# Cross-attention on eight cores: the sums of tile 0 and tile 12 of the keys join the run sums

## The edit

Tile 0 (by an accumulating DMA of its 65 rows) and tile 12 (by an add on GpSimd) join the run sums in the heads 0 to 6, which leaves three blocks of products with ones a head, all in the batch behind slot 3 of the next head, the block of run 0 ahead of the last context tile. The last head keeps tile 0 and tile 12 as blocks of their own, at its end. The order of the adds changes, the context tiles are batched 3, 3, 3, 3, 1, and the division's rounding moves from slot 9 to slot 8, its low part on GpSimd directly behind the division.

```diff
--- before.py
+++ after.py
@@ -66,39 +66,43 @@
 KEY_ORDER = (NT - 1, *range(NT - 1))
 EXTRA_PAIRS = (1, 6, 11)
 assert NT + len(EXTRA_PAIRS) == PAIRS
-RUNS = ((1, 2, 5, 8), (3, 4, 6, 9), (7, 10, 11))
-SINGLES = (0, 12)
-BY_DMA = (5, 6, 8, 9)
-ADD_ORDER = ((0, 2), (1, 4), (0, 5), (1, 6), (0, 8), (1, 9), (2, 10), (2, 11))
+RUNS = ((1, 2, 0, 5, 8), (3, 4, 6, 9), (7, 10, 11, 12))
+BY_DMA = (0, 5, 6, 8, 9)
+ADD_ORDER = ((0, 2), (0, 0), (1, 4), (1, 6), (0, 5), (1, 9), (0, 8), (2, 10), (2, 11), (2, 12))
 ADDS = sum(t not in BY_DMA for _, t in ADD_ORDER)
 MOVES = [sum(t in BY_DMA for t in r) for r in RUNS]
-SUMMED = {t for r in RUNS for t in r}
-
-
-def added_up_to(tile):
-
-    run = next(j for j, r in enumerate(RUNS) if tile in r)
-    tile = max(tile, RUNS[run][1])
+
+
+LAST_ALONE = (0, 12)
+LAST_RUNS = tuple(tuple(t for t in r if t not in LAST_ALONE) for r in RUNS)
+LAST_ADD_ORDER = tuple(add for add in ADD_ORDER if add[1] not in LAST_ALONE)
+LAST_BLOCKS = ((None, 0), (None, 12), (0, None), (1, None), (2, None))
+
+
+def added_up_to(tile, last):
+
+    runs, order = (LAST_RUNS, LAST_ADD_ORDER) if last else (RUNS, ADD_ORDER)
+    run = next(j for j, r in enumerate(runs) if tile in r)
+    if tile == runs[run][0]:
+        tile = runs[run][1]
     if tile in BY_DMA:
-        return "moved", run, 16 * (1 + sum(t in BY_DMA for r, t in ADD_ORDER[:ADD_ORDER.index((run, tile))] if r == run))
-    return "added", run, 1 + sum(t not in BY_DMA for _, t in ADD_ORDER[:ADD_ORDER.index((run, tile))])
-
-
-CONTEXTS = {5: (0, 1, 2), 8: (3, 4, 5, 6), 10: (7, 8), NT: (9, 10, 11), NT + 3: (12,)}
-BLOCKS = {10: ((None, 0),), NT: ((0, None),), NT + 3: ((None, 12), (1, None), (2, None))}
+        return "moved", run, 16 * (1 + sum(t in BY_DMA for r, t in order[:order.index((run, tile))] if r == run))
+    return "added", run, 1 + sum(t not in BY_DMA for _, t in order[:order.index((run, tile))])
+
+
+CONTEXTS = {5: (0, 1, 2), 8: (3, 4, 5), 10: (6, 7, 8), NT: (9, 10, 11), NT + 3: (12,)}
+BLOCKS = {NT + 3: (0, 1, 2)}
 BATCH_SLOTS = {at % NT for at in (*CONTEXTS, *BLOCKS)}
-BLOCK_ORDER = [block for at in sorted(BLOCKS) for block in BLOCKS[at]]
-RUN_BLOCK = {run: i for i, (run, _) in enumerate(BLOCK_ORDER) if run is not None}
-SINGLE_BLOCK = {tile: i for i, (_, tile) in enumerate(BLOCK_ORDER) if tile is not None}
+BLOCK_ORDER = [run for at in sorted(BLOCKS) for run in BLOCKS[at]]
 NB = len(BLOCK_ORDER)
 assert [t for at in sorted(CONTEXTS) for t in CONTEXTS[at]] == list(range(NT))
-assert sorted([*SUMMED, *SINGLES]) == list(range(NT)) and sorted(SINGLE_BLOCK) == sorted(SINGLES)
-assert sorted(RUN_BLOCK) == list(range(len(RUNS)))
+assert sorted(t for r in RUNS for t in r) == list(range(NT)) and sorted(BLOCK_ORDER) == list(range(len(RUNS)))
+assert sorted([*LAST_ALONE, *(t for r in LAST_RUNS for t in r)]) == list(range(NT))
 
 COPY_SLOT = 3
 RECIP_SLOTS = (4, 5, 6)
-DIVIDE_BEHIND, LOW_BEHIND = 5, 9
-HIGH_SLOT = 9
+DIVIDE_BEHIND, LOW_BEHIND = 5, 5
+HIGH_SLOT = 8
 MAX_SLOTS = (8, 8, 10, 10)
 NSB = 3
 
@@ -288,7 +292,7 @@
 
         def summed(n, tile):
 
-            how, run, count = added_up_to(tile)
+            how, run, count = added_up_to(tile, n == NKV - 1)
             if how == "moved":
                 return moved[run], n * MOVES[run] * 16 + count
             return added, n * ADDS + count
@@ -439,15 +443,15 @@
                 add_values(i)
 
             def add_tile(n, j, tile):
-                run = RUNS[j]
-                i = run.index(tile)
+                run = (LAST_RUNS if n == NKV - 1 else RUNS)[j]
+                i, rows = run.index(tile), rows_of(KEY_ORDER[tile])
                 if i == 1 and n >= 1:
-                    pool.wait_ge(denom_done, (n - 1) * NB + RUN_BLOCK[j] + 1)
+                    pool.wait_ge(denom_done, (n - 1) * NB + BLOCK_ORDER.index(j) + 1)
                 pool.wait_ge(exp_done, exps(n, tile))
                 if i > 1:
                     pool.wait_ge(*summed(n, run[i - 1]))
                 if tile in BY_DMA:
-                    nc.gpsimd.dma_start(run_sum[:, j, :], probs[:, tile, :], accum_op=ALU.add).then_inc(moved[j], 16)
+                    nc.gpsimd.dma_start(run_sum[0:rows, j, :], probs[0:rows, tile, :], accum_op=ALU.add).then_inc(moved[j], 16)
                 else:
                     nc.gpsimd.tensor_tensor(run_sum[:, j, :], probs[:, run[0], :] if i == 1 else run_sum[:, j, :],
                                             probs[:, tile, :], ALU.add).then_inc(added, 1)
@@ -462,9 +466,9 @@
                                         ALU.subtract).then_inc(attn_lo, 1)
 
             for n in range(NKV):
-                for i, (j, tile) in enumerate(ADD_ORDER):
+                for i, (j, tile) in enumerate(LAST_ADD_ORDER if n == NKV - 1 else ADD_ORDER):
                     add_tile(n, j, tile)
-                    if (n, i) == (0, 1):
+                    if (n, tile) == (0, 4):
                         add_values(NT - 1)
                     if n >= 1 and tile == DIVIDE_BEHIND:
                         divide(n - 1)
@@ -587,10 +591,7 @@
                 if n >= 1:
 
                     act.wait_ge(context_done, (n - 1) * NT + t + 1)
-                    if t in SUMMED:
-                        act.wait_ge(*summed(n - 1, t))
-                    else:
-                        act.wait_ge(denom_done, (n - 1) * NB + SINGLE_BLOCK[t] + 1)
+                    act.wait_ge(*summed(n - 1, t))
                 for h in range(HALVES):
                     j = n * TILES + t * HALVES + h
                     act.wait_ge(second_ready, j + 1)
@@ -600,7 +601,7 @@
             def copy_context(n):
 
                 act.wait_ge(context_done, (n + 1) * NT)
-                act.wait_ge(denom_done, (n + 1) * NB)
+                act.wait_ge(denom_done, (NKV - 1) * NB + len(LAST_BLOCKS) if n == NKV - 1 else (n + 1) * NB)
                 if n >= 1:
                     act.wait_ge(attn_done, n)
                 nc.scalar.activation(context[:, :, :].rearrange("p c q -> p (c q)"), bank[7], ACT.Copy).then_inc(context_copied, 1)
@@ -967,25 +968,26 @@
                                             skip_group_check=True)
                 last.then_inc(context_done, 1)
 
-            def denominators(n, block):
-                run, tile = block
+            def denominators(n, run, tile=None, stop=False):
                 if run is None:
                     pe.wait_ge(exp_done, exps(n, tile))
                     source, rows = probs[:, tile], rows_of(KEY_ORDER[tile])
                 else:
-                    pe.wait_ge(*summed(n, RUNS[run][-1]))
+                    pe.wait_ge(*summed(n, (LAST_RUNS if n == NKV - 1 else RUNS)[run][-1]))
                     source, rows = run_sum[:, run], P
                 for h in range(GH):
                     last = nc.tensor.matmul(denom_ps[h * HD:(h + 1) * HD, :], ones[0:rows, :],
                                             source[0:rows, h * QN:(h + 1) * QN], start=False,
-                                            stop=block == BLOCK_ORDER[-1], skip_group_check=True)
+                                            stop=stop, skip_group_check=True)
                 last.then_inc(denom_done, 1)
 
             def batch(n, at):
+                for run in BLOCKS.get(at, ())[:1]:
+                    denominators(n, run)
                 for t in CONTEXTS.get(at, ()):
                     context_tile(n, t)
-                for which in BLOCKS.get(at, ()):
-                    denominators(n, which)
+                for run in BLOCKS.get(at, ())[1:]:
+                    denominators(n, run, stop=run == BLOCK_ORDER[-1])
 
             def o_product(u, k):
                 if u == 0:
@@ -1039,11 +1041,11 @@
             batch(NKV - 1, NT)
             for t in CONTEXTS[NT + 3]:
                 context_tile(NKV - 1, t)
-            for which in BLOCKS[NT + 3][:-1]:
-                denominators(NKV - 1, which)
+            for run, tile in LAST_BLOCKS[:-1]:
+                denominators(NKV - 1, run, tile)
             for u in range(UN):
                 o_product(u, O_TILES)
-            denominators(NKV - 1, BLOCKS[NT + 3][-1])
+            denominators(NKV - 1, *LAST_BLOCKS[-1], stop=True)
 
             def o_lora(u):
                 qt, nn = divmod(u, H // BANK)
```

## What the kernel has to compute

```python
q = _lora_linear(hidden_states, Wq, Aq, Bq).reshape(bsz, q_len, NH, HD)
k = _lora_linear(traces, Wk, Ak, Bk).reshape(bsz, t_len, NKV, HD)
v = _lora_linear(traces, Wv, Av, Bv).reshape(bsz, t_len, NKV, HD)
...
scores = jnp.einsum('bhqd,bhtd->bhqt', q, k) / jnp.sqrt(jnp.asarray(HD, q.dtype))
attn = jax.nn.softmax(scores, axis=-1)
context = jnp.einsum('bhqt,bhtd->bhqd', attn, v)
context = jnp.transpose(context, (0, 2, 1, 3)).reshape(bsz, q_len, H)
return hidden_states + _lora_linear(context, Wo, Ao, Bo)
```

## Baseline

| what | value |
|---|---|
| time, median of 3 | 332.36 us (332.3 to 333.21) |
| the profiled execution | 332.36 us, span 330.2 us on core 7 |
| TensorE (PE) busy | 312.0 us, 94% |
| VectorE, ScalarE, GpSimd busy | 205.4, 190.7, 137.1 us |
| chain that ended last | PE 78%, DMA 9%, ACT 4%, DVE 3%, POOL 2%; L979, the denominator blocks, 5% |
| stretch 182 to 208 us, of 26.00 us | PE 25.66, DVE 19.24, ACT 18.98, POOL 16.21; granted clock 1.00; DMA share 0.71 |
| GpSimd's first add of a head (`run_sum<-probs`) | starts at 198.11 us in one head, at 221.36 us in the next |

### Profiler output for the unedited kernel

One profiled execution on the slowest core, in us unless ns is written; L12 is line 12 of the kernel. 1 busy time (PEld: TensorE's weight loads), 2 busy tenths in 40 slices (PEclk: granted clock), 3 DMA queues, 4 the chain that ended last, 5 costly groups with the idle time before them and its releaser, 6 DMA issues.

```text
span 330.2 us, 6048 instructions; the slowest of 8 cores (326.6 to 330.2 us)
## 1 busy us (share of the span) xinstructions
PE 312.0 (94%) x2404; PEld 231.2 (70%) x2404; DVE 205.4 (62%) x273; ACT 190.7 (58%) x368; POOL 137.1 (42%) x106
## 2 busy tenths in 40 slices
PE   3689979999999999999999999999999999999995
PEld 3688969999998987655665665655655565676674
DVE  2349895405667998667766776777767665640053
ACT  4256583416731136677675876867856767965610
POOL 2000160110330113675576377466475746746600
PEclk9899999999999999999999999999999999999999
DMA  6996959999065000494791991982995806945733
GB/s 154 242 289 210 285 144 305 235 240 297 4 170 120 0 0 2 87 187 108 134 211 34 173 195 30 190 174 54 170 242 130 168 0 125 198 127 111 145 126 130
DMA packets 22635, 49.07 MB, mean 149 GB/s; under 512 B 2768, under 2 KB 12496, under 8 KB 22608
## 3 DMA queue, kind: packets, MB, share of 16 engines
q1 hardware_dynamic: 18000, 31.92, 35.8%
q0 software_dynamic: 4608, 16.78, 27.8%
HBM read 23.82 MB, written 3.15 MB: 82 GB/s over the span
## 4 chain that ended last, share of the span: by engine, by line
PE 78%; DMA 9%; ACT 4%; DVE 3%; POOL 2%; SPq 1%; issue 1%; ACTq 0%; POOLq 0%
PE first L938 17%; PE bank L951 15%; PE bank L965 15%; PE first L998 7%; DMA wq_raw<-in_wq 6%; PE bank L979 5%; PE bank L860 5%; PE bank L850 4%; PE first L860 3%; PE bank L862 2%; POOL chunk L426 2%; ACT probs L597 2%; PE first L850 2%; DMA ctx_raw<-in_ctxT 2%; DMA k_stack<-keys 2%; PE first L862 1%
## 5 line engine op out<-in xcount | busy, mean ns | idle before, releaser
L716 DVE TENSOR_REDUCE part_max<-first 128x1 f32<-128x804 f32 x128 | 122.1, 987 | 35.7 <-PE first L938 34.1
L597 ACT ACTIVATE probs<-bank 128x512 f32<-128x512 f32 (+1 forms) x208 | 110.2, 599 | 46.5 <-PE bank L951 38.3
L938 PE MATMUL first<-k_stack,q_stack 96*128 96x402 f32 x256 | 73.8, 370 | 1.1 <-DMA k_stack<-keys 0.8
L951 PE MATMUL bank<-q_stack,k_stack 128*128 128x512 f32 (+1 forms) x208 | 72.4, 412 | 2.3 <-ACT probs L597 2.3
L452 POOL TENSOR_TENSOR run_sum<-probs 128x1024 f32<-128x1024 f32 x24 | 59.6, 2484 | 32.6 <-ACT probs L597 32.5
L938 PEld LDWEIGHTS first<-k_stack,q_stack 96*128 96x128 f32 x256 | 42.2, 189 | 26.7 <-DVE part_max L716 14.0
L965 PE MATMUL bank<-probs,values 128*32 128x256 f32 (+1 forms) x832 | 53.2, 384 | 0.0
L951 PEld LDWEIGHTS bank<-q_stack,k_stack 128*128 128x128 f32 (+1 forms) x208 | 37.9, 185 | 15.7 <-ACT probs L597 11.3
L450 POOL DMA_DIRECT2D run_sum<-probs x32 | 27.7, 867 | 40.7 <-DMA run_sum<-probs 32.0
L965 PEld LDWEIGHTS bank<-probs,values 128*32 128x32 f32 (+1 forms) x832 | 23.0, 109 | 23.2 <-ACT probs L597 8.3
L820 PE MATMUL first<-x_parts,chunk 128*128 128x256 f32 x192 | 28.8, 313 | 9.6 <-ACT chunk L485 5.2
(11 more groups left out here) (85 smaller groups left out, 334.8 us busy)
## 6 DMA issues: line engine op xcount, KB each, us to landing
run_sum<-probs POOLq DMA_DIRECT2D x32, 512.0 KB, 5.6
k_stack<-keys SPq DMA_DIRECT2D x24, 201.0 KB, 4.4
wq_raw<-in_wq SPq DMA_DIRECT2D x7, 512.0 KB, 10.4
ctx_raw<-in_ctxT SPq DMA_DIRECT2D x16, 192.0 KB, 7.6
q_stack<-q_scr SPq DMA_DIRECT2D x24, 128.0 KB, 4.3
wo_raw<-in_wo SPq DMA_DIRECT2D x5, 512.0 KB, 5.2
wq_raw<-in_wkv SPq DMA_DIRECT2D x8, 256.0 KB, 4.2
ctx_raw<-in_ctxT SPq DMA_DIRECT2D x16, 128.0 KB, 4.3
```

The source lines that it names most:

```text
L597: nc.scalar.activation(probs[0:rows, t, h * BANK:(h + 1) * BANK], second[j % NSB][0:rows, :], ACT.Exp, scale=SCALE).then_inc(exp_done, 1)
L716: nc.vector.tensor_reduce(part_max[:, u, half:half + 1], first[:, 2 * half:2 * half + 2, 0:CH], AX.XY, ALU.max).then_inc(first_read, 1)
L938: last = nc.tensor.matmul(first[:, c, 0:CH], q_stack[n % NS][0:S3, u * P:(u + 1) * P], k_stack[n % NS][0:S3, c * CH:(c + 1) * CH], start=T ...
L951: nc.tensor.matmul(second[j % NSB][0:rows_of(kt), :], k_stack[n % NS][:, kt * P:kt * P + rows_of(kt)], q_stack[n % NS][:, h * BANK:(h + 1) ...
```

## Forecast, written ahead of the run

The prediction took TensorE to set the pace in the attention heads: 332.4 us before, less 6.2 us for fewer denominator blocks, plus 1.0 us for waits, gives 327.2 us, range 325.4 to 330.6.

## Measured

The kernel now needs 1.4% more time.

The changed kernel takes 337.11 us (335.93 to 338.65), the kernel before 332.33 us: a ratio of 1.0143, with a 95% interval of 1.0098 to 1.0188. The profiled execution took 336.33 us, its slowest core (2) spans 334.2 us.

What follows compares the result with a forecast made beforehand.

Steps and rivals of the forecast that it cites:

- TensorE's gain: Attention heads, denominator blocks: two fewer blocks save TensorE 2 x 0.44 = 0.88 us a head, 6.2 us over seven heads.
- It fits by about half a microsecond: GpSimd's adds of tiles 10, 11 and 12 end near 221.3 us; the last denominator block needs them near 221.9.
- 1 us in all for waits: Allowance of 1 us on the kernel's time for waits such as those around the later division.
- The links of run 0: Accumulating transfers into run 0 on GpSimd's DMA queue: a third link is added, each taking 5.2 us.
- The sum of 18 us for run 0: Run 0's add and transfers take about 2.4 + 3 x 5.2 = 18 us, fitting a head of 22.4 us.
- The later division: Division comes later, ScalarE wants it one slot earlier; 1.27 us of ScalarE's idling for TensorE should cover most.
- The strongest counter-case: Attention heads: GpSimd's longer sequence with transfer waits becomes the pace, about 23.6 us a head, kernel 335 us; slower given 0.10.

## Afterwards

### Why the prediction was wrong

Forecast were 327.2 us; measured were 337.1 us, 1.4% slower than before. The main cause: GpSimd's in-order sequence of a head became the pace. From a head's first add to the next head's it now takes, in the heads 1 to 5, 23.05 us at the least and 23.54 us on average, and no idle time is left between the two heads, while TensorE would need only 22.37 us. With the last of GpSimd's three closing adds left out, 3.5 of the 4.0 us lost in the heads came back.

- **TensorE's gain: right.** The forecast took 0.88 us a head from the difference between one block (0.61 us) and two in a run (1.05 us). With both additions left out and the old order and rounding put back, the inner heads (1 to 5) fell from 23.24 to 22.37 us, 0.87 us, and the kernel took 326.9 us. The loop and what follows it fell by 5.6 us (means of the cores), for a forecast of 6.2: head 0's part did not shrink (21.56 to 21.48 us), and the last one even grew (24.35 to 24.6).
- **"It fits by about half a microsecond": wrong, and this is the step that failed.** The forecast let GpSimd's adds end at 221.3 us, ahead of the last block that TensorE needs at 221.9 us, and put down 1 us in all for waits. That compares the two once, inside one head. But the sequence repeats, and GpSimd's first add of that head starts at 198.11 us: by the forecast's own numbers the sequence is 221.3 - 198.11 = 23.2 us long, and a head was to take 22.4 us. Put otherwise, of the 2.44 us that GpSimd idled between two heads the new add takes 2.4 and the shorter head 0.88. A sequence that is 0.8 us too long is late by that much more in each head, and nearly all of the gain of 0.88 us is gone. Measured, GpSimd's heads take 23.05 us at the least; head 0, which TensorE alone passes in 21.5 us, takes 23.50 us. Against the kernel with neither addition and the old order, the loop of seven heads is 166.1 - 157.9 = 8.2 us longer: 2.0 in head 0, 5.9 in the five inner heads, 0.3 in the last.
- **The links of run 0: too short in the sum.** Run 0 is the sum of the tiles 1, 2, 0, 5 and 8, and the forecast let its three transfers take 5.2 us each. They are issued at 204.38, 209.72 and 216.49 and the last lands 6.9 us later, so the links take 5.3, 6.8 and 6.9 us, 19 us in place of 15.6. The last issue comes 15.05 us into the head, 0.56 us later three adds begin that take 7.7 us, and together that is 23.3 us, a full head. The sum of 18 us for run 0 left out that the closing adds stand behind its last issue in GpSimd's order.
- **The longer links have a visible neighbour.** Run 0's last transfer is now issued when the next heads' queries and keys are loaded, as the chain of waits of the changed kernel (its stretches in transfers: start, length) and the timeline of the load queue (SP) show:

```profile
193.16 6.81 DMA run_sum<-probs
...
216.49 6.90 DMA run_sum<-probs
...
239.52 7.18 DMA run_sum<-probs
```

```profile
216.97 1.28 SPq L380 DMA_DIRECT2D q_stack<-q_scr  x3
218.30 3.71 SPq L373 DMA_DIRECT2D k_stack<-keys  x3
```

  Before, that transfer was issued at 209.76, tile 9's at 212.45 and the loads from 215.33 on; now tile 9's goes out at 214.03, and both are under way with the loads. Both sides got slower; these are the transfers in the heads by their size, with the median us to landing, first before, then after:

```profile
k_stack<-keys SPq DMA_DIRECT2D x12, 201.0 KB, 4.3
...
q_stack<-q_scr SPq DMA_DIRECT2D x12, 128.0 KB, 3.7
```

```profile
k_stack<-keys SPq DMA_DIRECT2D x13, 201.0 KB, 6.1
...
q_stack<-q_scr SPq DMA_DIRECT2D x12, 128.0 KB, 5.9
```

  The Trainium skill ("DMA: Bandwidth & Descriptors", Issuing engines are not separate DMA queues) says that transfers run on the same 16 DMA engines and interleave, whichever engine issued them; these rows fit it (3.7 to 5.9 us and 4.3 to 6.1 us). How much of the 6.9 us is the loads and how much tile 9's transfer, issued 2.5 us ahead, was not taken apart.
- **Order and additions together.** With the tiles 0 and 12 left out of the denominators, the new order of the transfers (tile 6 ahead of 5, tile 9 ahead of 8) and the earlier rounding cost 0.9988 against 0.9865 of the time before, 1.2%, all of TensorE's gain: run 0's last transfer goes out 16.2 us into the head and not 10.9. With both additions the same order is the better one: with the old order the kernel took 346.2 us and its heads 25.1 us. The forecast looked at what is added and not at the reordering. What each costs depends on the other: from 0.9865 the new order adds 1.2 points and the additions then 1.6, up to 1.0143; taken the other way round, the additions add 6.0 points in the old order, and the new one gives 3.2 back. Order and rounding were changed together in these runs, so the rounding's share is not measured.
- **Which addition.** In the new order, with tile 12's add left out the ratio was 1.0026, with tile 0's transfer left out 1.0121, which is not clear of the changed kernel's 1.0143. The add of about 2.4 us on GpSimd weighs most. The transfer weighs little there because tile 5's, the next of its run, waits for tile 6's exponentials anyway. No run had only one of them in the old order, so how much tile 12 alone would cost there is open.
- **The later division: right.** It was expected to be covered; ScalarE waits 0.39 us for it, and 1.3 us in all from 130 to 297 us.
- **The strongest counter-case was the outcome.** It was named with 23.6 us a head and 335 us, and given one chance in ten. That the fit rested on half a microsecond in two chains, one of them with waits for landings, should have given it far more.

A wait of TensorE for run 0's landing looked like the cause in the profile after (5.5 us ahead of the denominator blocks). With the block put at the end of the batch, so that the landing had more time, the kernel took 341.8 us: TensorE then waited for GpSimd's last add, and GpSimd's next head for the moved block. The Trainium skill ("PSUM — Partial Sum Buffer", Engine vs sequencer instructions) calls GpSimd's queue a strict FIFO; the timelines agree: with both additions and the old order, tile 6's transfer is issued 1.3 us behind tile 5's, which had waited 2.01 us. It could have gone earlier: ScalarE's six halves of the tiles 6, 7 and 8 start at 210.72 us and take 3.14 us, so tile 6 was written at about 211.8 us (an estimate, a third of them), and its transfer went out at 213.76.

### What to carry to other kernels

When work moves from the bound engine to one with idle time, write down that other engine's whole sequence of one period, in its order, with the waits for landings in it, and compare the sum, from its first instruction to the end of its last, with the new, shorter period. That the last one ends ahead of its reader is not enough; the next period's first one must be able to start on time too. GpSimd was busy for 42% of the span before the change, and for 43.48 of 70 us in the heads, yet it had no room for one add of 2.4 us and one transfer a head. A busy share counts neither the waits for landings nor the order in which an engine that cannot overtake must take them. And price a transfer at the moment at which it will be issued, with what else is in flight then; slack under one link's spread is no slack.

### What the runs showed of the hardware

Accumulating transfers of 512 KB within the core took a median of 5.5 us from issue to landing in the heads before and 6.0 us after, 7.2 us at the longest of the stretches shown; the one of 260 KB (65 rows) took 4.8 us, so half the bytes did not halve it. In the run without tile 0's transfer, the second of two that were issued 0.6 us apart was followed only about 8 us later by the transfer that waited for it. With all sums and the old order, TensorE's granted clock was 0.57 on average from 203 to 207 us, right behind a wait of 2.06 us, and 1.00 again from 207 us on.
